# A graph layer with a gated mixture: job stages on a grid of half bodies, and edge weights made tile by tile

### What does this kernel compute?

```python
xn = layernorm(x)
w = alpha[edge_type, 0]; support = xn @ weight
g = segment_sum(w[:, None] * support[dst], src) + segment_sum(w[:, None] * support[src], dst) + bias
q, k, v = split(xn @ Wqkv)                    # 8 heads of 32
q = softmax(q, feature axis) * SCALE; k = softmax(k, node axis)
m = layernorm_gamma(((k^T v) applied to q) @ Wout)
x = x + g + m
z = layernorm(x)                              # the mixture ("job" below)
shared = relu(relu(z @ sW1 + sb1) @ sW2 + sb2) @ sW3 + sb3
experts = relu(relu(z @ eW1 + eb1) @ eW2 + eb2) @ eW3 + eb3      # 4 experts
gates = softmax(z @ gW + gb); top 2, softmax over the two
out = x + shared + sum over the two experts of weight * expert
```

### What was edited?

Three things. `weigh` replaces a compare, a product and a reduction over seven tiles by two short instructions for each tile, which compare, multiply and add up into one column; and two wide instructions for the one-hot rows by one `tensor_scalar` for each of eight rows (two small copies of edge weights go, since the row reads them where they lie). Jobs start on steps that are multiples of four, 16 steps apart instead of 17 (where the sums allow it), and their stages have new offsets, 47 steps in all instead of 34. The query's product goes to another PSUM bank, the residual part of `moments` becomes a stage of its own (`base`), residuals have three buffers, and the last job has its own rows for the gated values.

```diff
-    EVERY = 17
+    EVERY = 16
+    AT_Y, AT_MOMENTS, AT_ZN, AT_ZT, AT_LOG, AT_EA, AT_EB, AT_L2 = 5, 7, 11, 14, 16, 17, 20, 24
+    AT_GA, AT_GB, AT_GC, AT_GT, AT_SPREAD, AT_GATED, AT_OUT, AT_RES, AT_STORE = 17, 20, 22, 27, 29, 31, 42, 43, 46
+    SPAN = AT_STORE + 1
+    AT_SCALE, AT_QT, AT_MIX = 6, 13, 23
+    LEAD = AT_MIX - 6
+    AT_LN, AT_BASE = LEAD + AT_MOMENTS, LEAD + 11
+    AT_X, AT_BST = LEAD - 1, LEAD + 15
...
-    MLP_AT, at = [], P2_AT[-1] + 28
+    MLP_AT, at = [], P2_AT[-1] + 31
     for n in range(PAIRS):
         at = max(at, summed((needed(n) - 1) // 2) + 8)
+        at = -(-at // 4) * 4
         MLP_AT.append(at)
-        at += EVERY if n < PAIRS - 2 else 9
+        at += EVERY if n < PAIRS - 2 else 12
-    P3_AT = [t_ - 13 for t_ in [MLP_AT[0] - EVERY] + MLP_AT[:-1]]
+    P3_AT = [t_ - LEAD for t_ in [MLP_AT[0] - EVERY] + MLP_AT[:-1]]
...
             def weigh(k):
...
-                do(V.tensor_tensor(eq, rows[:, :, :, 0], mine.unsqueeze(2).to_broadcast([P, n_, SLOTS]), ALU.is_equal))
-                do(V.tensor_tensor(pr, eq, rows[:, :, :, 1], ALU.mult))
-                do(V.tensor_reduce(found[:, b:b + 2, c0:c1:by], match[:, :, 0:n_], AX.X, ALU.add))
+                for i in range(n_):
+                    c = c0 + by * i
+                    t.mark(V.scalar_tensor_tensor(match[:, 0, i], rows[:, i, :, 0], mine[:, i:i + 1], rows[:, i, :, 1],
+                                                  ALU.is_equal, ALU.mult, accum_out=found[:, b + 1, c:c + 1]))
+                    t.mark(V.scalar_tensor_tensor(match[:, 1, i], rows[:, i, :, 0], mine[:, i:i + 1], ones[:, 0:SLOTS],
+                                                  ALU.is_equal, ALU.mult, accum_out=found[:, b, c:c + 1]))
+                t.settle()
...
-                if hf == 1:
-                    t.mark(V.tensor_copy(wall[:, b, BT + 1:BT + 2], wall[:, b, BT:BT + 1]))
-                    do(V.tensor_copy(wall[:, b + 1, 0:1], wall[:, b, BT - 1:BT]))
...
-                    do(V.tensor_tensor(to, iota64.unsqueeze(1).to_broadcast([P, count, WINDOW]),
-                                       rel[:, b, sl].unsqueeze(2).to_broadcast([P, count, WINDOW]), ALU.is_equal))
-                    return V.tensor_tensor(to, to, wall[:, b, sl].unsqueeze(2).to_broadcast([P, count, WINDOW]), ALU.mult)
+                    return V.tensor_scalar(hot[:, k % 4, i], iota64, rel[:, b, c:c + 1], w, ALU.is_equal, ALU.mult)
...
             def moments(n, job, par):
...
-                        t.mark(V.bn_stats(stats[0:U, s], bank[4][0:U, s * D:s * D + D]))
+                        t.mark(V.bn_stats(stats[0:U, s], bank[5][0:U, s * D:s * D + D]))
...
+            def base(n):
+                dve.wait_ge(q_ln, 2 * n + 2)
+                dve.wait_ge(q_x, 16 * (n + 1))
+                t.settle()
+                if n:
+                    dve.wait_ge(q_st, 16 * n)
+                for s in range(2):
+                    t.mark(V.scalar_tensor_tensor(base_o[0:U, s], o_n[0:U, s], rbase[0:U, s:s + 1], x_in[0:U, s],
+                                                  ALU.mult, ALU.add))
+                t.settle()
+                V.tensor_tensor(base_o[0:U], base_o[0:U], gnnb_b[0:U].unsqueeze(1).to_broadcast([U, 2, D]),
+                                ALU.add).then_inc(q_base, 1)
...
             def mixture(job, o, par, stored=True):          # VectorE
-                if o == 14:
+                if o == AT_GA:
                     gates_a(job)
...
-                if o == 27:
+                if o == AT_GATED:
                     gated(job)
-                if o == 31:
+                if o == AT_RES:
                     result(job, par, stored)
...
             def mixture(job, o, ...):                       # TensorE
-                if o == 2:
+                if o == AT_Y:
                     graph_out(job, last)
-                if o == 10:
+                if o == AT_ZT:
                     turn_z(job, zouts)
...
-                if o == 30:
-                    mixed_out(job, oturns, last)
+                if o == AT_OUT:
+                    mixed_out(job, oturns, aggs)
```

More of the change, by code:

```diff
@@ L125, in earlier, with mixed @@
         return sum((t_ + off, m) < (step, n) for m, t_ in enumerate(MLP_AT[:-1]))
+    def mixed(step):
+        return sum(s_ + AT_MIX <= step for s_ in P3_AT)
     def due(step, starts, most):
@@ L234, in program @@
         base_in = piece(2, D)
-        res = piece(2, 2, D)
+        res = piece(3, 2, D)
         z_n = piece(2, D)
@@ L241, in program @@
         e2t = piece(NE // 2, U2)
-        e2g = e2t
+        rbase = piece(2)
         gs = piece(8, 2, NE)
@@ L282, in program @@
         diag = match_flat[:, 0:ACT_REL * P].rearrange("p (r e) -> p r e", r=ACT_REL)
+        h2t_l, e2t_l, g5t_l = (front[:, BT * ROW + a_:BT * ROW + b_] for a_, b_ in (
+            (0, U2), (U2, U2 * (1 + NE // 2)), (U2 * (1 + NE // 2), U2 * (2 + NE // 2))))
+        e2t_l = e2t_l.rearrange("p (q n) -> p q n", q=NE // 2)
         ek = sb("ek", [P, 2, 2, D])
@@ L355, in program @@
             "f_logits", "f_layer1", "f_layer1a", "f_layer1b", "f_relu1"))
+        f_ra = sem("f_relu1a")
         f_gl, f_ge, f_p, f_pe, f_g, f_gt, f_gtc, f_gb, f_2, f_h2, f_e2, f_e2g, f_o, f_res, f_st = (sem(n) for n in (
@@ L368, in banks, with gated_rows @@
             return (1, 6, 4, 3, 0) if isinstance(job, int) and job == LASTJOB else (2, 3, 4, 5, 7)
+        def gated_rows(job):
+            return (h2t_l, e2t_l, g5t_l) if isinstance(job, int) and job == LASTJOB else (h2t, e2t, g5t)
         def pair_rows(dram, n):
@@ L517, in beside @@
                         sp.dma_start(to, fro).then_inc(s_wm, 16)
-                for n, o in due(step, P3_AT, 22):
-                    if o == 11:
+                for n, o in due(step, P3_AT, AT_BST):
+                    if o == AT_X:
                         if n:
@@ L524, in beside @@
                         sp.dma_start(x_in[0:U], pair_rows(x, n)).then_inc(q_x, 16)
-                    if o == 22:
+                    if o == AT_BST:
                         sp.wait_ge(q_base, n + 1)
                         sp.dma_start(pair_rows(base_dram, n), base_o[0:U]).then_inc(q_st, 16)
-                for n, o in due(step + 4, MLP_AT, 36):
+                for n, o in due(step + 4, MLP_AT, SPAN + 3):
                     if o == 0:
@@ L531, in beside @@
                         load_agg(n, n)
-                    if o == 1:
+                    if o == 7:
                         sp.wait_ge(q_st, 16 * (n + 1))
                         load_rows(n, n)
-                    if o == 36:
+                    if o == AT_STORE + 4:
                         store_out(n, n)
@@ L789, in relu1 @@
                                           bias=eb1_s[:, e:e + 1])
-                if half:
-                    last.then_inc(f_r1, 1)
+                last.then_inc((f_ra, f_r1)[half], 1)
             def gate_exp(job):
@@ L802, in relu2 @@
                 act.wait_ge(f_2, job + 1)
-                act.wait_ge(f_o, job)
-                act.activation(h2t, bank[banks(job)[4]][:, 0:U2], ACT.Relu, bias=sb2_s[:, 0:1]).then_inc(f_h2, 1)
+                own_h2t, own_e2t, _ = gated_rows(job)
+                if own_h2t is h2t:
+                    act.wait_ge(f_o, job)
+                act.activation(own_h2t, bank[banks(job)[4]][:, 0:U2], ACT.Relu, bias=sb2_s[:, 0:1]).then_inc(f_h2, 1)
                 for q in range(NE // 2):
-                    last = act.activation(e2t[:, q], bank[banks(job)[2]][:, q * U2:q * U2 + U2], ACT.Relu, bias=eb2_s[:, q:q + 1])
+                    last = act.activation(own_e2t[:, q], bank[banks(job)[2]][:, q * U2:q * U2 + U2], ACT.Relu, bias=eb2_s[:, q:q + 1])
                 last.then_inc(f_e2, 1)
@@ L810, in copy_weights @@
                 act.wait_ge(f_gt, job + 1)
-                act.wait_ge(f_o, job)
-                act.copy(g5t[0:NE + 1], bank[banks(job)[4]][0:NE + 1, U2:2 * U2]).then_inc(f_gtc, 1)
+                own_g5t = gated_rows(job)[2]
+                if own_g5t is g5t:
+                    act.wait_ge(f_o, job)
+                act.copy(own_g5t[0:NE + 1], bank[banks(job)[4]][0:NE + 1, U2:2 * U2]).then_inc(f_gtc, 1)
             def mixture(job, o, par):
-                if o == 1:
+                if o == 0:
                     copy_agg(job)
-                if o == 8:
+                if o == AT_ZN:
                     normalize(job, par)
-                if o == 11:
+                if o == AT_ZT + 1:
                     copy_z(job)
-                if o == 13:
+                if o == AT_EA + 2:
                     relu1(job, 0)
-                if o == 14:
+                if o == AT_EB + 1:
                     relu1(job, 1)
-                if o == 15:
+                if o == AT_GA + 3:
                     gate_exp(job)
-                if o == 17:
+                if o == AT_L2 + 1:
                     relu2(job)
-                if o == 18:
+                if o == AT_GB + 3:
```

(134 more changed lines are left out.)

10 lines of the change are left out of this document (5 added, 5 removed).

### What did one profiled run look like?

How to read it: one execution, slowest core, us unless ns; L and a number is a source line. 1 busy time by engine, 2 the same in 40 slices (tenths; PEclk the granted TensorE clock), 3 DMA queues, 4 the chain that set the end, 5 groups by cost and what they waited for, 6 DMA issues and landing times.

```text
span 1396.4 us, 17099 instructions
## 1 busy us (share of the span) xinstructions
PE 1038.3 (74%) x5052; PEld 692.2 (50%) x5052; DVE 927.6 (66%) x2824; ACT 403.6 (29%) x1543; POOL 899.1 (64%) x900
## 2 busy tenths in 40 slices
PE   5158878845788777986778977788667896778877
PEld 3143456623556444654445644465444564445554
DVE  7553786598775586675876658667587665767731
ACT  6462351212223222232221322223222132222321
POOL 4576777777777765677666676667766667666200
PEclk9569998966897878887888787888787878788867
DMA  7786566756666655555555565555555556555310
GB/s 172 195 244 169 161 186 198 210 169 172 173 177 184 172 158 146 159 169 168 148 165 158 157 172 153 151 157 171 168 145 167 158 156 178 150 147 159 86 32 16
DMA packets 128227, 222.53 MB, mean 159 GB/s; under 512 B 26058, under 2 KB 86371, under 8 KB 128132
## 3 DMA queue, kind: packets, MB, share of 16 engines
q0 software_dynamic: 54752, 152.23, 39.4%
q1 hardware_dynamic: 73236, 69.18, 17.3%
q10 hardware_dynamic: 144, 0.01, 0.0%
HBM read 188.52 MB, written 32.82 MB: 159 GB/s over the span
## 4 chain that ended last, share of the span: by engine, by line
PE 48%; DVE 36%; issue 5%; DMA 5%; ACT 4%; SPq 1%; DVEq 0%; ACTq 0%
PE bank L1451 12%; PE bank L1560 5%; PE bank L1573 5%; PE bank L1611 4%; DVE found L1063 4%; DMA xn_in<-table 3%; PE bank L1597 3%; DVE hot L1076 3%; PE bank L1430 3%; PE bank L1403 3%; PE bank L1551 3%; PE bank L1609 2%; DVE match L1060 2%; DVE hot L1078 2%; PE bank L1474 2%
## 5 line engine op out<-in xcount | busy, mean ns | idle before, releaser
L611 POOL DMA_INDIRECT gath<-table,cols x831 | 835.2, 1005 | 359.5 <-issue 239.4
L1451 PE MATMUL bank<-gath,hot 128*64 128x256 f32 x1898 | 298.0, 466 | 192.8 <-DVE hot L1078 192.8
L1451 PEld LDWEIGHTS bank<-gath,hot 128*64 128x64 f32 x1898 | 151.5, 164 | 311.7 <-DVE hot L1078 210.9
L752 ACT ACTIVATE region<-bank,head 125x32 f32<-125x32 f32 x400 | 107.2, 285 | 253.9 <-DVE head L1156 253.9
L1215 DVE TENSOR_TENSOR region<-bank,region 125x512 f32<-125x512 f32 x25 | 17.3, 692 | 201.1 <-PE bank L1611 201.1
L1063 DVE TENSOR_REDUCE found<-match 128x14 f32<-128x672 f32 (+1 forms) x119 | 101.3, 852 | 4.1
L1573 PE MATMUL bank<-region 128*128 128x250 f32 x400 | 97.6, 389 | 0.0
L1573 PEld LDWEIGHTS bank<-region 128*128 128x128 f32 x400 | 81.0, 203 | 11.4
L1076 DVE TENSOR_TENSOR hot<-iota_w,rel 128x512 f32<-128x512 f32 (+1 forms) x120 | 82.4, 686 | 4.3 <-PE bank L1451 0.3
L1078 DVE TENSOR_TENSOR hot<-hot,wall 128x512 f32<-128x512 f32 (+1 forms) x120 | 82.4, 687 | 4.1
L788 ACT ACTIVATE region<-bank,eb_s 128x250 f32<-128x250 f32 x100 | 41.5, 466 | 150.4 <-PE bank L1573 150.4
(11 more groups left out here) (241 smaller groups left out, 1674.3 us busy)
## 6 DMA issues: line engine op xcount, KB each, us to landing
gath<-table,cols POOLq DMA_INDIRECT x831
agg_dram<-s_out SPq DMA_DIRECT2D x119, 64.0 KB
xn_in<-table SPq DMA_DIRECT2D x25, 250.0 KB
region<-in_x_dram SPq DMA_DIRECT2D x25, 250.0 KB
base_dram<-region SPq DMA_DIRECT2D x25, 250.0 KB
region<-agg_dram SPq DMA_DIRECT2D x25, 250.0 KB
region<-base_dram SPq DMA_DIRECT2D x25, 250.0 KB
out_dram<-region SPq DMA_DIRECT2D x25, 250.0 KB
```

The source lines that it names most:

```text
L611: pool.indirect_dma_start(gath[:, BT * par + i], None, table[0:N, :], bass.IndirectOffsetOnAxis(ap=cols[:, b, i:i + 1], axis=0)).then_inc( ...
L752: last = act.activation(q_e[0:U, s, h * DH:(h + 1) * DH], bank[6][0:U, s * D + h * DH:s * D + (h + 1) * DH], ACT.Exp, bias=head[0:U, 0, i: ...
L1451: last = M(bank[par][WINDOW * h:WINDOW * h + WINDOW, 0:D], hot[:, k % 4, i], gath[:, slot, 0:D], start=(s == (1 if b == h == 0 else 0)), s ...
```

### How long did it take before?

| | before |
|---|---|
| time, median of 3 runs (lowest to highest) | 1389.49 us (1388.68 to 1396.0) |
| the profiled execution: time, span | 1398.07 us, 1396.4 us |
| PE (matmul) busy, share | 1038.3 us, 74% |
| DVE (VectorE) busy, share, instructions | 927.6 us, 66%, 2824 |
| POOL (GpSimd) busy, share | 899.1 us, 64% |
| ACT (ScalarE) busy, share | 403.6 us, 29% |
| chain that ended last: PE, DVE, issue, DMA, ACT | 48%, 36%, 5%, 5%, 4% |

### What did the forecast say?

No engine full; GpSimd nearest a bound, its gathers waiting 105.3 us for TensorE, some 147 us over all half bodies. Of this 32 us, plus 23 us from shorter VectorE work, gave 55 us off: 1335 us, range 1285 to 1395 us.

### Did it help?

Slower: a run takes 3.0% more time than it did.

The changed kernel takes 1433.97 us (median of 4 runs, 1425.08 to 1444.22) against 1392.74 us (1388.68 to 1396.93) for the kernel before: a ratio of 1.0298, 95% interval 1.0199 to 1.0397. It is slower: the interval lies above 1, though its lower end stays just under a margin of 2%. The profiled execution has a span of 1423.4 us.

A forecast was written before the change was run, and what follows sets the result against it.

The forecast's parts named there:

- The price of a short instruction: VectorE's weighing: 14 and 8 short instructions at 0.12 and 0.14 us, 0.6 us less a half body, 70 us over 119.
- The way to the other side: Weighing: 22 short instructions take 4.4 us, not 3.4 us; 40 us more, about 1430 us; chance of slower 0.13.
- How much of VectorE's time comes through: Gather stage: a third of VectorE's 70 us saving counts, 23 us, from its 36% of the chain that ended last.
- The grid: Job stages: VectorE hands over one-hot rows before waiting for TensorE, residual work leaves moments; some 32 us of 147 us.
- The end: End of the last job, with buffers of its own: counted as nothing.

### Why was the prediction wrong?

The main cause of the slowdown: VectorE's weighing of a half body became longer, not shorter. The 22 short instructions cost 4.7 us where the wide ones cost 3.4 us, and TensorE's sums, and behind them GpSimd's gathers, wait for it: the gathers waited 18.8 us for TensorE with the new grid and the wide instructions, and 180.5 us with the short ones on the same grid. The short instructions put alone into the old kernel made it 4.6% slower (1448.95 against 1389.39 us); the new grid of job stages with the old wide instructions made it 5.0% faster (1318.49 us). By themselves the two halves would nearly cancel (60 us lost, 71 us won); on the new grid the short instructions cost 115 us, and so the whole change loses.

- **The price of a short instruction** is the step that failed. The prediction read the pitch of small instructions (from the start of one to the start of the next), 0.07 us, from two that have no operand read per partition (one value for each partition, as the key or the weight here), added 48 or 64 elements, and came to 0.12 and 0.14 us: 1.7 us for the keys and 1.1 us for the one-hot rows, 0.6 us less than before. These two figures fit the 0.61 us from one 512-element instruction to the next (809.18 to 809.79 below); by the 0.69 us that its own rows show for 512 elements they would be about 0.13 and 0.15 us, and the saving 0.2 to 0.4 us. Measured were 0.19 and 0.23 us, 2.82 and 1.87 us: less the two small copies that went, 1.2 us more than before. With constants in place of the operands read per partition, a key instruction took 0.12 us, just the estimate, and a one-hot row 0.105 us: each such operand adds about 0.06 us. The change has 14 of them in the keys and 16 in the rows of a half body, 1.8 us at that price, which is more than the 1.2 us lost. Rows of the trace before hinted at it: two `scalar_tensor_tensor` of 256 elements with one such operand took 0.88 us at 0.48 us each, so the second began 0.40 us after the first, while two `bn_stats` of 256 elements, another operation without one (0.76 us at 0.42 us each), began 0.34 us apart. The prediction took the cheaper kind. VectorE before, from its timeline, and the mean times (the figure before the last bar, in ns) from its groups of 400 to 1270 us:

```profile
802.04 0.76 DVE L1093 BATCH_NORM_STATS2 stats<-bank 125x6 f32<-125x256 f32 x2
808.27 0.88 DVE L1126 SCALAR_TENSOR_TENSOR region<-region,rstd 125x256 f32<-125x256 f32 x2
809.18 0.69 DVE L1129 TENSOR_TENSOR region<-region,gnnb_b 125x512 f32<-125x512 f32 x1
809.79 0.68 DVE L1155 TENSOR_REDUCE head<-bank 125x16 f32<-125x512 f32 x1
...
L1126 DVE SCALAR_TENSOR_TENSOR region<-region,rstd 125x256 f32<-125x256 f32 x40 | 17.7, 483 | 0.7
L1093 DVE BATCH_NORM_STATS2 stats<-bank 125x6 f32<-125x256 f32 x40 | 15.1, 420 | 0.0
```

- **The way to the other side** was that short instructions with an accumulator cost 0.2 us or more, 4.4 us a half body, about 1430 us. The price is nearly right, the reason is not: the accumulator costs 0.01 us of the 0.19, the operand read per partition 0.06. That 1430 us lies so near the measured time is luck: it counted no gain for the grid (71 us measured) and a third of the longer work as lost time (115 of 143 us measured), and these two errors cancel.
- **How much of VectorE's time comes through** was counted as a third, from its share of the chain of work that ended last. With the old offsets of the job stages it was 60 of about 143 us. On the new grid it was 115 us (1433.97 less 1318.49 us; 111 us by the ratios), most likely because the grid had removed the waits of VectorE in which longer work can hide: 2.63 us a half body before, 1.65 us with the grid alone. With the short instructions added these waits shrank by 0.79 us on the old grid and by 0.22 us on the new one. Adding the two parts of the change one by one, as the prediction did, misses that each changes the price of the other.
- **The grid**, new offsets that let VectorE hand over one-hot rows before it waits for TensorE, was right in direction and too small: 32 us counted, 71 us measured. It won most of the bound it was held against, the time in which the gathers wait for TensorE: 113.9 us of that wait in the whole kernel before, 18.8 us with the grid alone. Stretching the window's 105.3 us to 147 us by the number of half bodies was wrong, since the early stage has little of that wait. The mechanism is in the main the one given: VectorE's wait for a job's output fell from 152.6 to 10.4 us in 800 us. TensorE's own wait for one-hot rows from 400 to 1270 us fell less, from 137.3 us in 23 waits to 118.8 us in 64; the lines with the grid alone:

```profile
POOL gath L637 <- PE bank L1487: 11.2, 26, 1.4
PE bank L1487 <- DVE hot L1107: 118.8, 64, 8.6
```

Which part of the new grid made the gain (the offsets, the 16 steps between jobs, the separate residual stage, the third buffer), no run separates. Part of it may come from TensorE's clock, whose mean grant from 400 to 1200 us was 0.82 of its upper level (2.4 GHz) before and 0.91 with the grid alone; with the whole change it was 0.86. No run separates that either.
- **The end** was counted as nothing; from the last gather to the end of the span it was 94.2 us before, 100.5 us after and 100.7 us with the grid alone, 6 us more. With the short instructions alone, on the old grid, it was 93.5 us, so the loss goes with the grid; that it is the longer schedule of the last job was not tested by itself.

The Trainium skill, "VectorE: DVE Perf Modes", section "The TRN2 errata — SBUF-src ops pay a fixed extra latency per instruction", says that many small tiles pay a fixed cost each time that one large tile pays once, and advises 512 elements or more. The trace agrees that the tiles of 512 elements were the cheaper ones here, 1.41 against 1.87 us for the same rows. It does not show a fixed cost as the reason: at the 0.105 us that a row takes with two constants, eight would take 0.84 us, an estimate. The Trainium skill, "Vector Engine (DVE) Microarchitecture Reference", section "Measured stream behaviour on trn2", gives about 75 ns per instruction and 1.04 ns per column. By that a key instruction of 48 columns would take 0.125 us, an estimate. The trace agrees for a constant operand (0.12 us) and not for one read per partition (0.18 us).

### What carries over to other kernels?

Price a short instruction by a row of the same form, with the same number of operands read per partition, before cutting a wide one up: here the 48 or 64 elements were the smaller part of it. Test a change of schedule and a change of instructions apart, since a better schedule can take away the waits in which slower instructions hide: the same short instructions cost 60 us on the old schedule and 115 us on the new one. And when work that cannot be shortened (here the gathers) has 114 us of waits, these bound what a schedule can win: here 95 us of them went, and the time fell by 71 us.

### What did the runs show of the hardware?

An operand read per partition costs VectorE about 0.06 us in an instruction, as much as 50 elements of a wide one (512 elements: 0.61 us from start to start). An accumulator on a `scalar_tensor_tensor` shows as a record of its own of 0.08 us, but delays the next instruction, where that one doesn't need its result, by only 0.01 us (0.19 against 0.18 us). A `tensor_scalar` of 64 elements with two constants follows the one before after 0.105 us, less than the 0.14 us that 64 elements at the rate of the wide instructions on top of 0.07 us would take, an estimate.

Gathers are issued faster when VectorE works in short instructions: the mean time of one on GpSimd was 1005 ns before, 964 ns after, 1013 ns with the grid alone, 979 ns with the grid and the short one-hot rows alone, and 1000 ns with the grid and the short keys alone. The timeline of GpSimd before shows one such:

```profile
812.26 0.95 POOL L611 DMA_INDIRECT gath<-table,cols  x1 [0.30 <-issue]
813.51 1.41 POOL L611 DMA_INDIRECT gath<-table,cols  x1 [0.30 <-issue]
815.22 0.95 POOL L611 DMA_INDIRECT gath<-table,cols  x1 [0.30 <-issue]
```

The gather of 1.41 us lies beside the two wide one-hot instructions (813.41 to 814.82 us), its neighbours of 0.95 us do not. Of the 831 gathers before, 142 took over 1.05 us, and 129 of these ran while VectorE worked on a `tensor_tensor` of over 0.4 us; but so did 304 shorter ones. After the change 27 took over 1.05 us. The Trainium skill, "SBUF — State Buffer", section "Who interferes with whom", says that a VectorE instruction with two SBUF inputs contends with a GpSimd instruction that reads SBUF. The means agree with it: from before to the whole change a gather got 41 ns shorter, 34 us over 831 gathers, and from the grid alone to the whole change 49 ns, 41 us. No run here shows that issuing a gather reads SBUF, and the contention was not tested by itself. It is no reason for the slowdown, since it works the other way.
